# Order of the prologue: tokens turned and keys projected before the weight foldings, RMS factor of the queries applied to the query products

## What was changed

The loads of the tokens move ahead of `kab` and of the folding weights, and the rotary tables and `wqp` ahead of the second half of these weights. TensorE turns and projects all keys before the first folding; the second folding comes behind the rotary query products. The query latents are turned without the RMS factor; the factor is applied where the products are read out of PSUM. Eight small matmuls without use (`keep_warm`) are added between the modulation products. The scaling of `q_s`, a table load and the mask's conversion move, and two small loads (`qln2`) are gone.

```diff
@@ SyncE: order of the loads
-            sp.dma_start(kab[:], kab_d).then_inc(ld["kab"], 16)
             for g in range(2):
+                cols = slice(g * HALF, (g + 1) * HALF)
+                sp.dma_start(x_tok[:, cols], xk_d[:, cols]).then_inc(ld[f"xk{g}"], 16)
+
+            def folding_weights(g):
                 cols = slice(g * 8 * QL, (g + 1) * 8 * QL)
                 sp.dma_start(wqn[:, cols], wqn_d[:, cols]).then_inc(ld[f"wqn{g}"], 16)
-                cols = slice(g * HALF, (g + 1) * HALF)
-                sp.dma_start(x_tok[:, cols], xk_d[:, cols]).then_inc(ld[f"xk{g}"], 16)
-            sp.dma_start(rope_s[:], rope_d).then_inc(ld["rope"], 16)
+
+            sp.dma_start(kab[:], kab_d).then_inc(ld["kab"], 16)
+            folding_weights(0)
             sp.dma_start(wqp1[:], wqp1_d).then_inc(ld["wqp"], 16)
...
+            sp.dma_start(rope_s[:], rope_d).then_inc(ld["rope"], 16)
+            folding_weights(1)
             sp.dma_start(mask_s[:], mask_d).then_inc(ld["mask"], 16)
@@ ScalarE
             def take_a1(g):
-                act.wait_ge(a_mm, 2)
-                act.activation(a_1[:, g * BANK:(g + 1) * BANK], ps[:, A1_BANK + g, :], ACT.Copy).then_inc(a1_done, 1)
+                act.wait_ge(a_mm, g + 1)
+                act.activation(a_1[:].rearrange("p (b c) -> p b c", b=2)[:, :, g * P * 2:(g + 1) * P * 2],
+                               ps[:, A1_BANK:A1_BANK + 2, g * P * 2:(g + 1) * P * 2], ACT.Copy).then_inc(a1_done, 1)
...
-            act.wait_ge(cq_done, 1)
-            act.activation(sq_q, cq[:], ACT.Square, accum_out=ssq[:, SQ:SQ + 1]).then_inc(sq_done, 1)
-
-            act.wait_ge(qs_done, 2)
+            take_turned(0)
+            take_turned(1)
+
+            act.wait_ge(qs_done, 3)
             act.wait_ge(cqt_mm, 1)
...
+            act.wait_ge(cq_done, 2)
+            act.activation(sq_q, cq[:, 0:QL], ACT.Square, accum_out=ssq[:, SQ:SQ + 1]).then_inc(sq_done, 1)
...
-            take_turned(0)
-            take_turned(1)
-            take_a1(0)
-            take_a1(1)
             take_turned(2)
             take_turned(3)
+            take_a1(0)
             key_squares(0)
+            act.wait_ge(ld["mask"], 16)
+            act.activation(mask_b[:], mask_s[:], ACT.Copy).then_inc(round_done, 1)
             key_squares(1)
+            take_a1(1)
...
-                               ps[:, A2_BANK + g, :].rearrange("p (n c) -> p n c", c=KVL), ACT.Copy).then_inc(qabs_done, 1)
+                act.wait_ge(rms_done, 1)
+                act.activation(q_pairs[:, :, g, ROPE:DH], ps[:, A2_BANK + g, :].rearrange("p (n c) -> p n c", c=KVL), ACT.Copy,
+                               scale=rms[:, SQ:SQ + 1]).then_inc(qabs_done, 1)
@@ VectorE
-            for k in range(KH):
-                dve.scalar_tensor_tensor(w_c[:, k], w_in[:, k], ...
+            for cols in (slice(0, QL), slice(QL, CIN)):
+                for k in range(KH):
+                    dve.scalar_tensor_tensor(w_c[:, k, cols], w_in[:, k, cols], ...
...
+            dve.wait_ge(ld["xk0"], 16)
+            statistics([0, 1, 2, 3], 1)
             dve.wait_ge(sq_done, 1)
             dve.tensor_scalar(ms[:, SQ:SQ + 1], ssq[:, SQ:SQ + 1], 1.0 / QL, RMS_EPS, ALU.mult, ALU.add).then_inc(ms_done, 1)
-            dve.wait_ge(rms_done, 1)
-            dve.tensor_scalar(cqn[:, 0:QL], cq[:], rms[:, SQ:SQ + 1], None, ALU.mult).then_inc(cqn_done, 1)
-            dve.tensor_scalar(cqn[:, QL:], cq[:, P:QL], rms[:, SQ:SQ + 1], None, ALU.mult).then_inc(cqn_done, 1)
-            dve.wait_ge(ld["xk0"], 16)
-            statistics([0, 1, 2, 3], 1)
+            dve.wait_ge(ld["xk1"], 16)
+            statistics([4, 5, 6, 7], 5)
...
-                    dve.tensor_tensor(half(dst, g).rearrange("p h (s d) -> p (h s) d", d=HR), src,
-                                      rope_s[:, i, SQ].unsqueeze(1).to_broadcast([P, 16, HR]), ALU.mult).then_inc(qrot_done, 1)
+                    dve.scalar_tensor_tensor(half(dst, g).rearrange("p h (s d) -> p (h s) d", d=HR), src, rms[:, SQ:SQ + 1],
+                                             rope_s[:, i, SQ].unsqueeze(1).to_broadcast([P, 16, HR]), ALU.mult,
+                                             ALU.mult).then_inc(qrot_done, 1)
 
             key_tokens(0)
-            take_a2()
-            dve.wait_ge(ld["xk1"], 16)
-            statistics([4, 5, 6, 7], 5)
-            key_squares(0)
+            take_a2(0)
             dve.wait_ge(ld["rope"], 16)
             rotary_keys(0)
+            key_squares(0)
             key_tokens(1)
             key_latents(0)
+            rotary_products(0)
+            take_a2(1)
+            rotary_products(1)
             key_squares(1)
             rotary_keys(1)
-            rotary_products(0)
             key_latents(1)
-            rotary_products(1)
@@ TensorE
             modulation(CA_BANK, wmod_a[:, :, HID:]).then_inc(mod_mm, 1)
+            keep_warm(2, FRONT_BANK)
             pe.wait_ge(ld["mod_sa"], 16)
             modulation(SA_BANK, wmod_a[:, :, 0:HID]).then_inc(mod_mm, 1)
+            keep_warm(3, FRONT_BANK)
...
             mm.then_inc(bias_mm, 1)
+            keep_warm(3, FRONT_BANK)
...
-            pe.wait_ge(ld["kab"], 16)
-            fold_queries(0)
-            pe.wait_ge(cqn_done, 2)
-            pe.transpose(ps[:, CQT_BANK, 0:P], cqn[:, 0:P], ident)
-            pe.transpose(ps[:, CQT_BANK, P:2 * P], cqn[:, P:], ident).then_inc(cqt_mm, 1)
             turn_tokens(0)
             turn_tokens(1)
+            pe.wait_ge(cq_done, 2)
+            pe.transpose(ps[:, CQT_BANK, 0:P], cq[:, 0:P], ident)
+            pe.transpose(ps[:, CQT_BANK, P:2 * P], cq[:, P:], ident).then_inc(cqt_mm, 1)
             pe.wait_ge(brow_done, 1)
+            pe.wait_ge(wc_done, 4)
             key_projections(0)
-            fold_queries(1)
             turn_tokens(2)
             turn_tokens(3)
             key_projections(1)
+            pe.wait_ge(ld["kab"], 16)
+            pe.wait_ge(xp_done, 2)
+            fold_queries(0)
             pe.wait_ge(cqt_done, 2)
-            pe.wait_ge(a1_done, 2)
+            pe.wait_ge(ld["wqp"], 48)
+            products(wqp1, wqp2, ROT_BANKS)
+            pe.wait_ge(a1_done, 1)
             pe.wait_ge(a2_done, 1)
-            products_first(a_1, A2_BANK)
-            pe.wait_ge(ld["wqp"], 48)
-            products_first(wqp1, A1_BANK)
-            products_second(wqp2, A1_BANK)
-            products_second(a_2, A2_BANK)
+            fold_queries(1)
...
             turn_keys(0)
+            pe.wait_ge(a1_done, 2)
+            pe.wait_ge(a2_done, 2)
+            products(a_1, a_2, (A2_BANK, A2_BANK + 1))
             first_gate()
```

More of the change, by code:

```diff
@@ L129, in build @@
         var_e, rstd = sb("var_e", [P, NT + 1]), sb("rstd", [P, NT + 1])
-        q_s, qln2 = sb("q_s", [P, 2]), sb("qln2", [P, 2])
-        cq, cqn, cq_t1, cq_t2 = sb("cq", [P, QL]), sb("cqn", [P, 2 * P]), sb("cq_t1", [P, P]), sb("cq_t2", [P, P])
+        q_s = sb("q_s", [P, 2])
+        cq, cq_t1, cq_t2 = sb("cq", [P, 2 * P]), sb("cq_t1", [P, P]), sb("cq_t2", [P, P])
         ssq, ms, rms = sb("ssq", [P, NT + 1]), sb("ms", [P, NT + 1]), sb("rms", [P, NT + 1])
@@ L173, in build @@
         ld = {n: sem("ld_" + n) for n in ("small", "mod_ca", "mod_sa", "win", "ident", "mask", "rope", "kab", "wqp", "oab", "wo",
-                                          "mod_b", "wqn0", "wqn1", "xk_q", "xk0", "xk1", "qln2")}
+                                          "mod_b", "wqn0", "wqn1", "xk_q", "xk0", "xk1")}
         ld_exp = [sem(f"ld_exp{e}") for e in range(E)]
@@ L181, in build @@
             "ln_stat", "ln_mv", "ln_var", "ln_rstd", "qs_done", "round_done"))
-        cq_mm, ck_mm, cq_done, ck_done, sq_done, ms_done, rms_done, cqn_done, cqt_mm, cqt_done = (sem(n) for n in (
-            "cq_mm", "ck_mm", "cq_done", "ck_done", "sq_done", "ms_done", "rms_done", "cqn_done", "cqt_mm", "cqt_done"))
+        cq_mm, ck_mm, cq_done, ck_done, sq_done, ms_done, rms_done, cqt_mm, cqt_done = (sem(n) for n in (
+            "cq_mm", "ck_mm", "cq_done", "ck_done", "sq_done", "ms_done", "rms_done", "cqt_mm", "cqt_done"))
         krot_dve, kpe_dve, qpe_dve = sem("krot_dve"), sem("kpe_dve"), sem("qpe_dve")
@@ L210, in build @@
         block = ctx.enter_context(nc.Block())
-        CA_BANK, SA_BANK, MEAN_BANK, BIAS_BANK, CQ_BANK, CQT_BANK = 7, 5, 0, 1, 2, 7
-        XP_BANKS = (2, 7)
+        CA_BANK, SA_BANK, MEAN_BANK, BIAS_BANK, CQ_BANK, CQT_BANK = 5, 6, 0, 1, 2, 7
+        XP_BANKS = (3, 4, 6, 2)
+        ROT_BANKS = (2, 7)
         A1_BANK, A2_BANK = 3, 5
-        WARM_BANK, REST_BANK = 6, 3
+        WARM_BANK, FRONT_BANK, REST_BANK = 6, 4, 3
         MODB_BANK = 2
-        V2_BANKS, GA_BANK, GB_BANK = (4, 5, 5, 5), 2, 0
+        V2_BANKS, GA_BANK, GB_BANK = (4, 5, 5, 5), 4, 0
         ACC_BANK, OUT_BANK = 4, 5
@@ L299, in _ @@
             act.dma_start(ident_s[:], ident_d).then_inc(ld["ident"], 16)
-            for g in range(2):
```

(101 more changed lines are left out.)

## The computation

```python
mod = silu(c) @ wmod                        # sa, ca, ga, sb, cb, gb
h = layernorm(x) * (1 + ca) + sa
q = rmsnorm(h @ wq_a.T, q_a_ln_w) @ wq_b.T  # 192 latents, then 16 heads x (128 + 64)
ckv = h @ wkv_a.T                           # 64 latents and 64 rotary columns
kv, k_pe = rmsnorm(ckv[..., :64], kv_a_ln_w), rope(ckv[..., 64:])
q_nope, q_pe = q[..., :128], rope(q[..., 128:])
q_abs = einsum('bhsd,hdc->bhsc', q_nope, q_absorb)      # q_absorb: part of wkv_b
scores = (q_abs @ kv.T + q_pe @ k_pe.T) * SCALE
```

## Baseline

| what | value |
|---|---|
| time, median of 2 runs | 116.79 us (116.46 to 117.12) |
| the profiled execution: its time, and its span | 116.19 us, 114.4 us |
| spans of the 8 cores | 112.1 to 114.4 us |
| granted TensorE clock, slowest core (3), others | 0.970, 0.985 to 1.000 |
| TensorE busy (share of the span) | 103.5 us (90%) |
| VectorE, ScalarE, GpSimd busy | 73.2, 63.3, 60.9 us |
| chain that ended last, by engine | TensorE 65%, DMA 10%, GpSimd 8%, VectorE 7% |

### Profiler output for the unedited kernel

How to read it: one execution, slowest core, us unless ns; L and a number is a source line. 1 busy time by engine, 2 the same in 40 slices (tenths; PEclk the granted TensorE clock), 3 DMA queues, 4 the chain that set the end, 5 groups by cost and what they waited for, 6 DMA issues and landing times.

```text
span 114.4 us, 2408 instructions; the slowest of 8 cores (112.1 to 114.4 us)
## 1 busy us (share of the span) xinstructions
PE 103.5 (90%) x874; PEld 85.0 (74%) x874; DVE 73.2 (64%) x213; ACT 63.3 (55%) x156; POOL 60.9 (53%) x54
## 2 busy tenths in 40 slices
PE   6857879889979999979999999999997999999990
PEld 6734558773557967758899899988886787788990
DVE  0136544877979799898789967859435676223471
ACT  1901224465269668777996887957883311225540
POOL 0000113059591199965480194866996979944420
PEclk9999999999999999999999999999999657999999
DMA  1699999999999999993000000000000000000001
GB/s 40 160 243 300 291 305 336 296 352 394 272 301 309 324 346 360 303 315 163 0 6 0 0 0 6 0 3 0 6 0 3 0 0 0 0 0 6 3 0 46
DMA packets 4332, 15.69 MB, mean 137 GB/s; under 512 B 736, under 2 KB 1760, under 8 KB 4064
## 3 DMA queue, kind: packets, MB, share of 16 engines
q1 hardware_dynamic: 4016, 15.47, 42.7%
q10 hardware_dynamic: 304, 0.07, 0.3%
HBM read 15.40 MB, written 0.13 MB: 136 GB/s over the span
## 4 chain that ended last, share of the span: by engine, by line
PE 65%; DMA 10%; POOL 8%; DVE 7%; SPq 3%; ACT 2%; issue 2%; DVEq 0%; POOLq 0%; ACTq 0%
PE ps L1257 13%; DMA x_tok<-in_xk 10%; PE ps L1081 7%; POOL lo L877 6%; PE ps L1279 5%; PE ps L1159 4%; PE ps L988 4%; PE ps L1042 3%; PE ps L1101 3%; PE ps L994 3%; PE ps L1121 3%; PE ps L1153 3%; PE ps L1131 2%; PE ps L1054 2%; PE ps L1175 2%
## 5 line engine op out<-in xcount | busy, mean ns | idle before, releaser
L877 POOL TENSOR_TENSOR lo_first<-w_first,w_hi 128x1536 fp32r<-128x1536 f32 x4 | 13.8, 3457 | 10.2 <-ACT w_hi L411 10.2
L799 POOL TENSOR_TENSOR rstd<-var_e,half_neg 128x4 f32<-128x4 f32 (+1 forms) x3 | 2.6, 867 | 18.6 <-DVE var_e L529 18.6
L391 ACT ACTIVATE probs<-ps,neg_use 128x128 f32<-128x128 f32 x32 | 8.9, 360 | 1.0 <-DVE neg_use L648 1.0
L773 DVE TENSOR_TENSOR act_lo<-ps,act_hi 128x256 fp32r<-128x256 f32 x8 | 3.4, 425 | 8.6 <-ACT act_hi L479 8.4
L479 ACT ACTIVATE act_hi<-ps 128x256 fp32r<-128x256 f32 x8 | 3.1, 385 | 8.9 <-PE ps L1266 8.8
L1153 PEld LDWEIGHTS ps<-v_either,probs_t 128*128 128x128 f32 x48 | 6.4, 190 | 1.3 <-issue 0.8
L1159 PE MATMUL ps<-k_tok,probs_t 128*64 128x65 f32 x192 | 7.4, 226 | 0.0
L401 ACT ACTIVATE probs_t<-ps 128x512 f32<-128x512 f32 x8 | 4.8, 606 | 4.1 <-PE ps L1121 4.1
L1159 PEld LDWEIGHTS ps<-k_tok,probs_t 128*64 128x64 f32 x192 | 6.2, 137 | 1.0
L1257 PE MATMUL ps<-w_hi,h_hi 128*128 128x512 f32 x16 | 6.7, 505 | 0.3 <-ACT h_hi L461 0.3
L1153 PE MATMUL ps<-v_either,probs_t 128*128 128x130 f32 x48 | 6.8, 278 | 0.1
(11 more groups left out here) (223 smaller groups left out, 303.7 us busy)
## 6 DMA issues: line engine op xcount, KB each, us to landing
w_first<-in_w_exp SPq DMA_DIRECT2D x4, 768.0 KB, 25.1
wo<-in_wo SPq DMA_DIRECT2D x1, 2048.0 KB, 24.1
wqn<-in_wqn SPq DMA_DIRECT2D x2, 768.0 KB, 11.4
wqn<-in_w_exp SPq DMA_DIRECT2D x2, 768.0 KB, 27.5
x_tok<-in_xk SPq DMA_DIRECT2D x2, 512.0 KB, 13.1
wmod_b<-in_wmod_b SPq DMA_DIRECT2D x1, 1024.0 KB, 17.0
x_t<-in_w_exp SPq DMA_DIRECT2D x1, 768.0 KB, 22.7
x_tok<-in_w_exp SPq DMA_DIRECT2D x1, 768.0 KB, 24.8
```

Of the source, the lines that this page charges most:

```text
L391: act.activation(probs[:, p % 2, u * P:(u + 1) * P], sx(p % 2)[:, u * P:(u + 1) * P], ACT.Exp, bias=bias[:, u:u + 1]).then_inc(exp_x, 1)
L877: pool.tensor_tensor(w_parts[e][1][:, :, parts], w_exp[e][:, :, parts], w_parts[e][0][:, :, parts].bitcast(F32), ALU.subtract).then_inc(lo ...
```

## On the chip

Faster: a run takes 1.4% less time than it did.

The changed kernel takes 114.89 us, the median of 27 executions (113.02 to 116.81). Against the kernel before, undisturbed executions of both compared (eight of the changed kernel, 113.02 to 114.38 us), the ratio is 0.9857 with a 95% interval of 0.9809 to 0.9905: faster by 1.4%, which is 1.67 us of the 116.79 us (1.1 to 2.2). The time is inside the forecast range of 114.8 to 117.4 us, close to its lower end, and the gain is more than twice the forecast 0.7 us.

What follows compares the result with a forecast made beforehand. TensorE was taken as the bound: 2.5 us of its idle time go, 0.6 + 0.3 + 0.5 + 0.4 us come back, so the turned queries start about 0.7 us earlier; predicted 116.1 us, range 114.8 to 117.4 us.

Steps and rivals of the forecast that it cites:

- TensorE is the bound, and only its idle time can be won: From query latents to turned queries TensorE idles only about 2.5 us; the earlier token load is worth only that.
- New waits give part back: About 0.3 and 0.5 us for token copies, 0.5 us for the second folding's copy, 0.4 us for the absorbed queries' copy.
- The idle matmuls: Of eight, the last three stand on the path: up to 1.1 us, 0.6 counted, as VectorE's weights are awaited there anyway.
- The same work on TensorE: The change's work on TensorE, from query latents to turned queries, is the same, apart from eight added idle matmuls.
- GpSimd's rotary sums: The change lets the rotary sums start some 0.8 us before their 31.24 us.
- The second folding's weights just in time: Now last before the mask, which landed at 24.65 us; the folding wants them near 25.8 us.
- The feared way to the other side (118.5 us): VectorE's fixed order waits for the first folding before rotating keys, weights land 2 us later than read, and products slip.
- The gain carries to the end: Turned queries start about 0.7 us earlier, near 32.0 us; the later stages, an unbroken TensorE chain, carry that to the end.

## Review

### Why the prediction was right

The main cause of the gain is the new order of TensorE's work together with the matching order of the loads. TensorE's idle time between the query projection and the first turned queries fell from 2.69 to 1.20 us in the mean of the eight cores, and that stretch from 20.21 to 18.97 us. With the new loads alone the kernel took 1.033 times as long as before; with the whole change except that the loads stayed in their old order it took 1.020 times; with the whole change 0.9857 times, and much the same with the RMS factor put back (0.9855) or the idle matmuls taken out (0.9865). The new front (idle matmuls, query scales and table load, without the two small loads) put alone into the kernel before gave 1.002. The two reorderings without the rest were not run, nor were the four PSUM banks that the changed kernel has for turned tokens instead of two.

- **TensorE is the bound, and only its idle time can be won.** Right. The prediction put this at about 2.5 us; the eight cores had 2.69. The chain of waits named the token load for 11.89 us, but the tokens' earlier landing was worth only the idle time behind it. On the old order of work, earlier tokens made TensorE wait 3.90 to 4.83 us for the folding weights. The single waits of the profiled core were a poor guide: it waited 0.61 us for the normalized latents and 0.20 us for the first folding's weights, but the mean over the eight cores was 0.33 and 0.62 us, so what vanished most was the wait for those weights.
- **New waits give part back.** The total is right by luck. 0.3 and 0.5 us for token copies and 0.4 us for the absorbed queries' copy were counted, 1.2 us, and 1.20 us of idle time was left. But the token copies cost 0.25 us and not 0.8, the absorbed queries' copy 0.38 us, and the copy of the second folding 0.50 us in the mean (0.66 on the profiled core, 0.90 on another). The prediction priced that copy at about 0.5 us in its text and left it out of its sum; with it the sum would have been a gain of 0.2 us.
- **The idle matmuls.** This is the most mis-sized term of the sum. 0.6 us was counted for the three in front of the query projection; the time from the query tile's turn to the projection rose only from 2.83 to 3.06 us, 0.23 us, as they hid part of a wait for VectorE's weights (two cores of the kernel before took 3.23 us there; the other six took 2.69, which makes nearly 0.4 us). Taken out of the changed kernel, which scales the weights of the queries first, they gave back 0.54 us there (2.52 us).
- **The same work on TensorE.** It took a little more. The stretch fell by 1.24 us and its idle time by 1.49, so the rest grew by 0.25 us. The products of latents and weights took 2.97 and 2.95 us in their two groups (20.91 to 23.88 and 26.75 to 29.70 us on the profiled core), 5.44 us in one group before (25.12 to 30.56 us); why is not shown. All told, 1.49 - 0.25 - 0.23 us, and 0.14 us because the query tile was turned at 10.07 instead of 10.21, make 1.15 us, where the forecast had 0.7; the first turned queries came 1.14 us earlier in the mean (32.11 instead of 33.25).
- **GpSimd's rotary sums.** Forecast about 0.8 us earlier, they came 2.0 us earlier (29.24 instead of 31.24), since the rotary products now come before the second folding. It bought nothing more, as ScalarE's absorbed queries then came last (0.38 us of waiting).
- **The second folding's weights just in time.** Read right for the landing, a little late for the need: TensorE wanted them at 24 us, not near 25.8, and two of the eight cores waited 0.26 and 0.31 us for them.
- **The feared way to the other side (118.5 us).** VectorE, in its fixed order, was to be held up by the first folding and by weights that land 2 us late. It was held up a little, and through another load: it copied the second folding only after the keys, for which it needed the rotary tables, and after the first rotary products. On the two cores where it waited longest for the tables (0.78 and 0.56 us), TensorE waited 0.90 and 0.88 us for the copy; on the three that started latest and had the tables in time, 0.33 us.
- **The gain carries to the end.** Right. From the first turned queries to the end, cores that kept their full clock took 79.2 to 79.4 us before and 79.0 to 79.1 us after.

The mean span of the eight cores fell from 112.95 to 111.49 us, 1.46 us: 1.14 us up to the first turned queries and 0.32 us behind them. With the new front alone the part behind them also took 79.0 to 79.1 us at full clock, though that kernel as a whole gained nothing; the cause of this part stays open. What is left to the measured 1.67 us (1.1 to 2.2) lies within its interval. The slowest core often sets the time for another reason, which adds scatter to both kernels: in 23 of the 28 executions of the changed kernel whose cores are on record the slowest core was one whose mean clock was below 0.99. Cores with a mean clock of 0.999 or more had a median span of 111.0 us, those at 0.975 or less 113.1 us.

The order of landings bears on all of this. With the tokens moved ahead in the one queue, their median time to landing fell from 13.1 to 8.1 us on the profiled cores and that of `kab`, one of the two inputs of the foldings, rose from 7.5 to 9.7 us, while the mask behind them all landed at 24.4 us against 24.65 us. The Trainium skill, in "DMA: Bandwidth & Descriptors", section "Queues, rings and completion order", says that on each DMA engine the descriptors are consumed in ring order, though completion is not strictly first in, first out; by that rule, the trace agrees.

### What to carry to other kernels

When one engine is busy nearly all the time, read a load in the chain of waits as worth the idle time behind it, here 2.69 us against 11.89 us of chain, and no more. Order the loads by the order in which that engine will want them, and change both orders together: each half alone cost 2 to 3%, the lower clock behind the new idle time included. Look at the waits of several cores before pricing one: the wait for the normalized latents was 0.61 us on the profiled core and 0.33 us in the mean. A long chain of small steps, like an RMS factor, need not be shortened if other work can be put ahead of what needs it: with the factor put back the changed kernel was no slower (0.9855).

### What the runs showed of the hardware

An idle TensorE can cost more than the idle time, and the length of the idle time alone does not tell whether it will. In the changed kernel with the loads in their old order, the eight cores waited 2.05 to 3.64 us for the tokens. After 3.29 us one core took 3.61 us for eight key projections and another, after the same 3.29 us, 2.38 us; one took 3.48 us after only 2.05 us of idle time, and one 2.02 us, the full speed, after 2.16. In the kernel before with the new loads, after 4.05 us the granted clock was 0.62 and 0.53 in the two stretches of 2 us from 16 us on, and the folding took 2.83 us instead of 1.62.

Late in the kernel the clock falls on some cores and not on others, with the same program. The changed kernel's core 4 and then its core 3, stretch by stretch (us; busy time and instructions of PE, PEld, DVE, ACT, POOL; granted clock as a share of full speed; DMA share; GB/s):

```profile
85.00:88.00 3.00, 1.91 (x16) 1.64 (x15) 1.86 (x8) 1.08 (x3) 2.04 (x3) 0.99 0.01 3
88.00:90.00 2.00, 2.00 (x6) 1.62 (x6) 1.32 (x2) 0.44 (x2) 2.00 (x2) 0.50 0.00 0
90.00:92.00 2.00, 2.00 (x9) 1.71 (x8) 1.13 (x6) 0.25 (x1) 1.72 (x1) 0.50 0.00 0
92.00:94.00 2.00, 2.00 (x6) 1.59 (x5) 1.72 (x9) 0.14 (x1) 1.59 (x2) 0.50 0.00 0
```

```profile
85.00:88.00 3.00, 1.91 (x14) 1.62 (x14) 1.73 (x8) 1.08 (x4) 2.10 (x2) 1.00 0.01 3
88.00:90.00 2.00, 1.92 (x12) 1.57 (x11) 1.88 (x5) 0.12 (x2) 2.00 (x2) 1.00 0.00 0
```

Both had TensorE busy for 1.91 of the 3 us ahead of it, at a point where it waits for GpSimd and the second layer norm. Core 4 then ran some 7 us at 0.50 and needed 81.9 us from its first turned queries to the end, core 3 79.0 us. The Trainium skill, in "TensorE: Matmul & The Clock Gate", section "What's actually happening", names two states of this clock, 1.2 and 2.4 GHz; the 0.50 of whole stretches agrees with the lower one.

At the start, two of the eight cores of the changed kernel ran the first pair of modulation matmuls in 2.05 and 2.04 us instead of 1.10, and a third in 1.81, though the clock column shows 1.00 there; why is not shown.
